# A dense stage worked in two token halves instead of one pass over 512 tokens

## The diff under test

All of the dense stage is done on two halves of 256 tokens (h = 0, 1). A fill now holds two pieces of 256 columns: gate and up of the same channels, or two channel blocks. Gate and up fills go through all six channel blocks of half 0 and then of half 1, then both down products follow; all 72 groups are spread over 54 of the 64 steps. The two halves of the residual and the norms, the transposes, time mixing, channel mixing, the shared expert and the logits follow each other step for step. The scans of half 1 start from the last column of half 0. The tanh and up results have four buffers in place of two, in other tensors.

```diff
-        th = flat(hB[:]).rearrange("p (k t) -> p k t", t=T)
-        ut = flat(z[:]).rearrange("p (k t) -> p k t", t=T)
+        H = T // 2
+        th = [pp[:, i // 2, 1 + H * (i % 2):1 + H * (i % 2 + 1)] for i in range(4)]
+        ut = [aa[:, i // 2, 1 + H * (i % 2):1 + H * (i % 2 + 1)] for i in range(4)]
...
+            order = [("T1", 0), ("T1", 1)] + [("GU", g) for g in range(NG)] + [("DOWN", 0)]
+            order += [("DOWN", 1), ("T2", 0), ("T2", 1)] + [(x, h) for h in range(2) for x in ("K", "V", "R")]
+            order += [("WO", 0), ("T3", 0), ("WO", 1)] + [("CK", q) for q in range(CKS)] + [("CR", 0), ("T3", 1)]
+            order += [("CK", q) for q in range(CKS, 2 * CKS)] + [("CV", 0), ("CR", 1), ("CV", 1)]
+            for h in range(2):
+                order += [("T4", h)] + [("S", h)] * shared + [("LG", h)]
+            return order + [("SD", h) for h in range(2)] * shared
...
-            DOWN_FROM, DOWN_AFTER = 28, 12
+            DENSE, DENSE_STEPS = 4 * NG + NT * NI, 54
+            GATE_AT = [FIRST + (4 * (g + 1) * DENSE_STEPS - 1) // DENSE for g in range(NG)]
+            A0_AT, B0_AT, C0_AT, A1_AT, T2_AT = 50, 54, 58, 60, 62
...
+                    def gate_up_product(g, part):
+                        h, m = divmod(g, NI)
+                        n = P if m < NI - 1 else ILAST
+                        up, k = divmod(part, 2)
+                        to = fill("GU", g) if part == 0 else bank(number["GU", g])
+                        ins = pe.matmul(to[0:n, H * up:H * up + H], (wgate, wup)[up][:, k, m * P:m * P + n], hT[:, k, cols(h)],
+                                        start=(k == 0), stop=(k == 1))
+                        if part == 3:
+                            ins.then_inc(*B_mm.up(1))
...
-                        if doB and s < 4 * NI:
-                            gate_up_product(s // 4, s % 4)
-                        elif doB and s >= DOWN_FROM:
-                            n = N_DOWN - DOWN_AFTER
-                            for i in range(n):
-                                if s == DOWN_FROM + i * (STEPS - DOWN_FROM) // n:
-                                    down_product(i)
+                        if doB:
+                            at = s - FIRST
+                            for i in range(DENSE):
+                                if at == i * DENSE_STEPS // DENSE:
+                                    dense_product(i)
+                            if s == T2_AT:
+                                transposed("T2", 0, hB, B_h.to(1))
...
-                    if doB:
-                        for i in range(N_DOWN - DOWN_AFTER, N_DOWN):
-                            down_product(i)
...
+                            if m == 1:
+                                transposed("T2", 1, hB, B_h.to(2))
+                            for at, stage, h in ((3, "K", 0), (3, "V", 0), (4, "R", 0), (5, "K", 1), (5, "V", 1), (6, "R", 1)):
+                                if m == at:
+                                    mixed(stage, h)
+                            for at, h in ((11, 0), (15, 1)):
+                                if m == at:
+                                    pe.wait_ge(*B_rwkv.to(h + 1))
+                                    tokens("WO", h, wkv[0], wo1, NC)
+                            if m == 13:
+                                transposed("T3", 0, hB, B_h.to(3))
...
+                        channel_keys(0)
+                        channel_receptance(0)
+                        transposed("T3", 1, hB, B_h.to(4))
...
+                        channel_keys(1)
+                        channel_values(0)
+                        channel_receptance(1)
+                        channel_values(1)
...
-                        if doC and m >= 3:
-                            put_rows(4 * (m - 3), 4 * (m - 2) if m < NI - 1 else NT * TOPK)
+                        if doC and g >= 4:
+                            put_rows(3 * (g - 4), 3 * (g - 3) if g < NG - 1 else NT * TOPK)
...
-                        if doB and s % 4 == 2 and s // 4 < NI:
-                            gate(s // 4)
+                        if doB:
+                            for g in range(NG):
+                                if s == GATE_AT[g]:
+                                    gate(g)
+                            if s == A0_AT:
+                                swiglu_out(0)
+                            if s == B0_AT:
+                                swiglu_add(0)
+                            if s == C0_AT:
+                                norm_twice(0)
+                            if s == A1_AT:
+                                swiglu_out(1)
...
+                        decays(0)
+                        decays(1)
+                        time_mixing(0)
+                        time_out(0)
+                        time_mixing(1)
+                        channel_mixtures(0)
```

More of the change, by code:

```diff
@@ new lines, in bank_order @@
+        def bank_order(dense, shared, last):
+            if last:
+                return [("S", 0), ("S", 1), ("SD", 0), ("SD", 1)]
+            if not dense:
+                return []
+            order = [("T1", 0), ("T1", 1)] + [("GU", g) for g in range(NG)] + [("DOWN", 0)]
+            order += [("DOWN", 1), ("T2", 0), ("T2", 1)] + [(x, h) for h in range(2) for x in ("K", "V", "R")]
+            order += [("WO", 0), ("T3", 0), ("WO", 1)] + [("CK", q) for q in range(CKS)] + [("CR", 0), ("T3", 1)]
+            order += [("CK", q) for q in range(CKS, 2 * CKS)] + [("CV", 0), ("CR", 1), ("CV", 1)]
+            for h in range(2):
+                order += [("T4", h)] + [("S", h)] * shared + [("LG", h)]
+            return order + [("SD", h) for h in range(2)] * shared
@@ L549, in _, with fill @@
                     if shared:
-                        sp.wait_ge(*B_sh.to(2))
-                        sp.dma_start(d["acc"][0][(B - 1 if last else bB) * T:((B - 1 if last else bB) + 1) * T]
-                                     .rearrange("(j p) c -> p j c", p=P), as_tokens(wkv[0])).then_inc(*B_out.up(16))
+                        row = (B - 1 if last else bB) * T
+                        for h in range(2):
+                            sp.wait_ge(*B_sh.to(h + 1))
+                            sp.dma_start(d["acc"][0][row + H * h:row + H * h + H].rearrange("(j p) c -> p j c", p=P),
+                                         aa[:, h, 1:T + 1].rearrange("p (j c) -> p j c", c=C)).then_inc(*B_out.up(16))
                     if last:
-                        sp.wait_ge(*B_out.to(16))
+                        sp.wait_ge(*B_out.to(32))
                 @block.tensor
                 def _(pe):
-                    def fill(n):
+                    def fill(*name):
+                        n = number[name]
                         if n >= 2:
-                            pe.wait_ge(*free[n - 2][0].to(free[n - 2][1]))
+                            by, count = read_off[order[n - 2]]
+                            pe.wait_ge(*by.to(count))
                         else:
@@ L579, in channels @@
[L579 to L584, removed]
-                        ins.then_inc(*B_mm.up(1))
[L587 to L620, removed]
+                    def transposed(stage, h, src, ready):
+                        pe.wait_ge(*ready)
+                        to = fill(stage, h)
+                        for k in range(NC):
+                            for j in range(2):
+                                ins = pe.transpose(to[:, H * k + j * P:H * k + (j + 1) * P], src[:, 2 * h + j, k * P:(k + 1) * P],
+                                                   ident[:])
+                        ins.then_inc(*B_mm.up(1))
@@ new lines, in down_product @@
+                    def down_product(h, i):
+                        j, k = divmod(i, NI)
+                        if i == 0:
+                            pe.wait_ge(*B_hid.to(NI * (h + 1)))
+                        to = fill("DOWN", h) if i == 0 else bank(number["DOWN", h])
+                        end, at = P if k < NI - 1 else ILAST, H * h + j * P
+                        ins = pe.matmul(to[:, j * C:(j + 1) * C], big[0:end, k, at:at + P], wdown[0:end, k, :],
+                                        start=(k == 0), stop=(k == NI - 1))
+                        if i == 2 * NI - 1:
+                            ins.then_inc(*B_mm.up(1))
@@ new lines, in dense_product, with channels @@
+                    def dense_product(i):
+                        if i < 4 * NG:
+                            gate_up_product(i // 4, i % 4)
+                        else:
+                            down_product(*divmod(i - 4 * NG, 2 * NI))
+                    def channels(h, name, w, outs, src):
+                        to = fill(*name)
+                        for at, c in enumerate(outs):
+                            for k in range(NC):
+                                ins = pe.matmul(to[:, H * at:H * at + H], w[:, k, c * P:(c + 1) * P], src[:, k, cols(h)],
+                                                start=(k == 0), stop=(k == NC - 1))
```

(66 more changed lines are left out.)

506 lines of the change are left out of this document (255 added, 251 removed).

## The program it belongs to

```python
x = x + ln(attention(ln(x)))      # 32 query heads, 8 key heads of 8 channels, causal
x = x + ln(swiglu(ln(x)))         # per token: (silu(g * gs) * (u * us)) @ down.T * ds, 704 inner
x = x + ln(rwkv(ln(x)))           # time mixing, then channel mixing
x = x + ln(experts(ln(x)))        # 32 experts, 6 per token, 96 slots each, and a shared one

def rwkv(x):
    h = layer_norm(x)
    hh = time_shift(h)                        # the token before; 0 ahead of the first
    k, v, sr = (mix of h, hh) @ Wk, @ Wv, sigmoid(@ Wr)
    x = x + (sr * scan_over_tokens(k, v)) @ Wo  # a running max and two running sums per channel
    g = layer_norm(x)
    gg = time_shift(g)
    kf = square(relu((mix of g, gg) @ Wck))   # 1024 wide
    return x + sigmoid((mix of g, gg) @ Wcr) * (kf @ Wcv)
```

## Where the time went without the edit

| | |
|---|---|
| time, median of 3 runs | 1198.51 us |
| the profiled execution | 1199.77 us, its span 1198.0 us |
| TensorE (PE) busy | 825.7 us, 69% of the span, 4364 matmuls |
| VectorE (DVE) busy | 692.4 us, 58% |
| GpSimd (POOL) busy | 416.4 us, 35% |
| ScalarE (ACT) busy | 365.8 us, 31% |
| granted TensorE clock, mean | 0.864 of full speed |

### Profiler output for the unedited kernel

One profiled execution on the slowest core, in us unless ns is written; L12 is line 12 of the kernel. 1 busy time (PEld: TensorE's weight loads), 2 busy tenths in 40 slices (PEclk: granted clock), 3 DMA queues, 4 the chain that ended last, 5 costly groups with the idle time before them and its releaser, 6 DMA issues. The chain is left out here.

```text
span 1198.0 us, 12343 instructions
## 1 busy us (share of the span) xinstructions
PE 825.7 (69%) x4364; PEld 463.9 (39%) x4364; DVE 692.4 (58%) x1392; ACT 365.8 (31%) x571; POOL 416.4 (35%) x507
## 2 busy tenths in 40 slices
PE   5266855988889788797978879677773358507820
PEld 2132323453346434443564444236332136305610
DVE  6393034797664789676558885744525842503426
ACT  2004820206822230483304128620310211203412
POOL 1002500206723136375211636721163112263743
PEclk9697986999999899898989999889886669658975
DMA  2793123000013101001120000020610000007875
GB/s 70 253 302 116 45 87 84 1 3 20 36 56 95 57 21 68 15 35 47 60 76 18 25 9 28 36 66 18 249 36 0 1 0 1 20 15 218 190 192 192
DMA packets 75686, 85.70 MB, mean 72 GB/s; under 512 B 15301, under 2 KB 60352, under 8 KB 75620
## 3 DMA queue, kind: packets, MB, share of 16 engines
q1 hardware_dynamic: 66568, 76.98, 20.2%
q0 software_dynamic: 8192, 6.74, 3.0%
q10 hardware_dynamic: 864, 1.18, 0.3%
HBM read 43.10 MB, written 42.92 MB: 72 GB/s over the span
## 5 line engine op out<-in xcount | busy, mean ns | idle before, releaser
L1086 DVE TENSOR_REDUCE negmax<-psum 128x2 f32<-128x256 f32 (+3 forms) x256 | 193.4, 816 | 27.7 <-PE psum L687 26.1
L955 POOL TENSOR_SCALAR_AFFINE_SELECT probs<-probs 128x256 f32<-128x256 f32 x256 | 143.1, 584 | 170.2 <-ACT probs L841 167.8
L841 ACT ACTIVATE probs<-psum 128x1024 f32<-128x1024 f32 x128 | 125.0, 1038 | 218.6 <-PE psum L698 217.9
L685 PE MATMUL psum<-kst,qst 128*128 128x128 bf16 (+3 forms) x512 | 119.1, 305 | 61.9 <-DMA qst<-probs 36.4
L938 POOL TENSOR_TENSOR rsB<-veB,mhalf 128x4 f32<-128x4 f32 (+1 forms) x32 | 27.4, 856 | 244.8 <-DVE veB L457 244.8
L971 POOL DMA_INDIRECT slots_d<-routed,idx x96 | 93.9, 978 | 47.6 <-issue 27.7
L718 PE MATMUL psum<-probs,vaug 128*32 128x512 f32 (+3 forms) x1024 | 86.5, 482 | 26.6 <-POOL probs L955 19.3
L687 PE MATMUL psum<-causal,identb 128*128 128x128 bf16 x512 | 99.3, 222 | 0.0
L685 PEld LDWEIGHTS psum<-kst,qst 128*128 128x128 bf16 x512 | 50.3, 99 | 123.6 <-issue 55.0
L698 PE MATMUL psum<-qst,kst 128*128 128x512 bf16 (+2 forms) x384 | 75.2, 327 | 23.8 <-ACT probs L841 14.9
L963 POOL TENSOR_TENSOR big<-big,z 128x512 f32<-128x512 f32 (+1 forms) x24 | 30.6, 1276 | 109.4 <-ACT z L827 70.4
(11 more groups left out here) (236 smaller groups left out, 1407.2 us busy)
## 6 DMA issues: line engine op xcount, KB each, us to landing
heads_d<-hout SPq DMA_DIRECT2D x32, 256.0 KB, 2.0
probs<-in_we SPq DMA_DIRECT2D x20, 384.0 KB, 6.5
acc_d<-x SPq DMA_DIRECT2D x3, 2176.0 KB, 17.1
qst<-probs SPq DMA_DIRECT2D x42, 128.0 KB
probs<-acc_d SPq DMA_DIRECT2D x7, 512.0 KB, 7.7
slots_d<-x SPq DMA_DIRECT2D x1, 3468.0 KB, 17.8
big<-slots_d SPq DMA_DIRECT2D x32, 96.4 KB, 5.2
kst<-probs SPq DMA_DIRECT2D x42, 64.0 KB
```

The source lines that it names most:

```text
L685: pe.matmul(psum[:, to, 0:(i + 1) * P], qst[:, j, i * P:(i + 1) * P], kst[:, par, j // 2, 0:(i + 1) * P], start=True, stop=True)
L841: act.activation(probs[:, at + par, 0:OWN], pflat[:, 1024 * par:1024 * par + OWN], ACT.Exp, scale=SCALE).then_inc(*sc_exp.up(1))
L955: pool.affine_select(out=blocks, in_=blocks, compare_op=ALU.is_ge, fill=0.0, base=0, pattern=[[0, 2], [1, P]], channel_multiplier=-1).then ...
L1086: dve.tensor_reduce(negmax[:, i, 2 * j:2 * j + 2], psum[:, to:to + 2, 0:(i + 1) * P], AX.X, ALU.max, negate=True).then_inc(*mx_rd.up(1))
```

## On the chip

The kernel now needs 7.5% more time.

The changed kernel took 1289.37 us (median of 4 runs, 1284.53 to 1294.81) against 1199.84 us of the kernel before (4 runs, 1196.69 to 1201.85): a ratio of 1.075, 95% interval 1.07 to 1.08. It is 7.5% slower. The profiled execution's span is 1282.8 us, its mean granted TensorE clock 0.834 where it was 0.864.

A forecast was written before the change was run, and what follows sets the result against it. TensorE was taken as the fuller engine in the maxima beside attention, a serial chain as the last batch's limit. 1198.5 + 15 - 27 - 30 gave about 1157 us, 8 times in 10 between 1132 and 1188.

The forecast's parts named there:

- The out-projection moved in among the score pairs: Beside attention, behind the pairs: out-projection and half the third transposes leave the tail, 9 us per iteration, 27 us won.
- The maxima, where 15 us were to be lost: Score-maxima stretch beside attention: TensorE, the fuller engine, gets 8.5 us more; some 5 should not fit, three times.
- 3.4 us per iteration for gate and up matmuls of half the columns: In the maxima: 24 matmuls of 706 ns become 48 of about 423 ns, 3.4 us more on TensorE.
- the twelve down matmuls: In the maxima: down matmuls that followed the maxima now stand among them, 5.1 us more on TensorE.
- The last batch, 30 us to be won: Last batch, alone: halves let engines overlap, 24 us won, plus 6 of the 30 us in which TensorE is full.
- half of two stretches: Last batch, around the third transposes and at the end: half of 49 us, 24, won by overlapping engines.
- The strongest way to end slower: VectorE gate waits 25 us, all 8.5 us on top 25, last batch's scatter wait 9, only 45 won: 1213 us.
- That the low clock of the last batch would rise: Last batch's two stretches: granted clock of 0.58 and 0.66 should rise too; nothing counted for it.

## Looking back

### Why the prediction was wrong

The forecast was 1157 us, 41 us faster; the kernel took 1289.4 us, 7.5% slower. The main cause of the outcome is the order in which the work stands in the engines' queues, not the work in halves: with every operation of the dense stage left halved and the order put back to that of the kernel before, as nearly as halves allow, the kernel took 1203.5 us, 0.9992 of the kernel before in the same rounds (0.9965 to 1.0018). The largest single wait was TensorE's at the out-projections among the score pairs, 42.3 us.

Changed piece by piece, one on top of the other, the 86 us came back as 15.5 us for the inverse deviation of the next batch's norm (a helper operation on GpSimd, made at score pair 2 in place of 6; the kernel before has it at 6 too, where its wait was 1.13 us), 39.4 us for the out-projections and third transposes (behind the score pairs, in the old order of what follows), and 30.9 us for the norms and the second down product (behind the search for the maxima) together with the fourth transposes. How much falls to each piece depends on that sequence: the out-projections alone, moved first and with a flaw in the order behind the pairs, gave back only 4.6 us. The kernel before itself took between 1199.8 and 1203.7 us in the rounds that these times come from, so that a difference of a few us says little.

Point by point. The three iterations beside attention are cut in four stretches: the search for the score maxima, the score pairs, the tail (up to attention's out-product) and the end (up to the next batch's first transposes).

- *The out-projection moved in among the score pairs, counted as a gain of 9 us per iteration in the tail.* This is the step that failed worst. The tails did become 17.2 us shorter over three iterations, and the ends behind them 10.7 us longer: there the second half's fourth transposes stood behind the first half's shared expert, and TensorE waited 7.8 us for it in each iteration (with the fourth transposes back ahead of the shared expert the ends took 71.8 us in place of 81.5). But the place that the out-projection was moved to was not priced. There TensorE waited for the recurrence, 6.9 and 7.2 us in each iteration (42.3 us in all), with the attention pairs queued behind it, and the pairs took 57.4 us more. The wait was built into the order: GpSimd makes a product that the recurrence needs at pair 11, VectorE has 6.3 us of work behind it, and TensorE comes to the first out-projection at pair 11 too. When VectorE's chain was made earlier by the inverse deviation at pair 2, the six waits stayed (45.6 us). I had read that TensorE idles at the end of the tail, and not when the out-projection's input is ready. Before the change the recurrence ended at 337.6 us in the first iteration and TensorE's last values product began at 338.0 us, so the whole recurrence was ready only when the pairs were over. VectorE's last operation of the recurrence and TensorE's product, the kernel before:

```profile
336.32 1.31 DVE L1172 SCALAR_TENSOR_TENSOR big<-big,wkv 128x1024 f32<-128x1024 f32 x1
```

```profile
338.04 2.36 PE L718 MATMUL psum<-probs,vaug 128*32 128x512 f32 x32 [2.98 <-POOL probs L955]
```

- *The maxima, where 15 us were to be lost.* The direction was right, the size was not: 38.5 us. The term counted TensorE's matmuls alone. The residual and the norms of the dense stage on VectorE, 8.8 us per iteration, had moved into the same loop, and I left them out. With these and the second down product moved back the loop became 33.9 us shorter. The other part of the term, 3.4 us per iteration for gate and up matmuls of half the columns, did not show: in that run all of them were still halved, and TensorE was busy for 176.5 us in the three loops, against 175.9 us before the change. The price was taken from the mean length of one matmul in the trace, which holds time that overlaps its neighbours: back to back, 32 channel-key matmuls of 256 columns took 7.13 us and 32 of 512 columns 14.16 us, nearly the same per column. The count was off as well: the trace records each of these matmuls twice, so that 48 gate and up records a batch became 96, not 24 became 48. That the twelve down matmuls (24 records) at 5.1 us came near the 5.93 us that they took before the change is luck, a count too small by half and a price about twice too high.
- *The last batch, 30 us to be won.* It won 6.7 us (196.0 to 189.3). The first half reached its out-projection 10.3 us sooner, but the second half's recurrence then stood in front of the channel keys: 6.2 us lost there, 1.3 in the channel stage, 4.0 won at the end. TensorE waited 14.6 and 10.7 us for the recurrences of the two halves, together about as long as the 24.7 us before. I had taken half of two stretches as overlap without asking which engine's chain would fill them. With the queues in the old order the last batch won 11.6 us.
- *The strongest way to end slower, 1213 us, by late gates, full matmul prices and scatter issues ahead of the second down product.* One of its three waits came: the second down product of the last batch waited 13.5 us for GpSimd where it was 6.7, but in a batch that became faster. VectorE's waits at the gates were 9.9 us in the three iterations and 8.1 before the change, not 25 us more. What decided, TensorE's queue among the pairs and VectorE's waits of 18.5 and 16.9 us for one inverse deviation, was not in it.
- *That the low clock of the last batch would rise.* Nothing was counted for it. Around the third transposes the granted clock was 0.58 (0.60 before, in the same cut) and at the end of the batch 0.63 (0.64). In the mean of the kernel it fell, from 0.864 to 0.834 of full speed, and from 0.93 to 0.81 in the pairs of the first iteration, where the new waits are.

### What to carry to other kernels

Work moved into another engine's idle time has two prices: the time that it takes there, and the wait for its input, which everything queued behind it shares. Before moving it, read from the trace when its last input is ready, follow that input over every queue that it passes (here GpSimd's, where a product that it needs stands behind the masks), and check that it is early by more than it can be delayed. And when one engine's chain is moved forward, walk the small helper operations that it calls on others: a 1.01 us operation placed for the old schedule held VectorE for 18.5 us.

### What the runs showed of the hardware that was not expected

A wait cost TensorE more than its length here. Windows of the changed kernel, the wait ahead of the first out-projection of the first iteration, and its eight matmuls as the trace records them, then their row in the timeline:

```profile
339.80:346.75 6.95, 0.06 (x1) 0.00 (x0) 6.24 (x5) 2.42 (x4) 2.90 (x5) 0.84 0.10 38
346.75:350.30 3.55, 3.55 (x8) 2.67 (x9) 0.00 (x0) 0.00 (x0) 0.00 (x0) 0.50 0.02 5
```

```profile
346.75 3.78 PE L642 MATMUL psum<-wo,big 128*128 128x256 f32 x8 [6.90 <-DVE big L1293]
```

After 6.9 us of idle time the granted clock is 0.50, which is the lower of the two levels, 1.2 GHz, and eight matmuls take 3.78 us. Later in the same iteration, in the stretch behind the score pairs, where the granted clock is 1.00, eight of the same shape (the receptance, L642 below) take 1.89 us. The Trainium skill, page "TensorE: Matmul & The Clock Gate", section "What's actually happening", says that the clock is gated to half unless the engine has been busy; the granted clock of 0.50 behind the wait agrees.

Halving the columns of float32 matmuls cost TensorE next to nothing where they run back to back (7.13 us for 32 of 256 columns, 14.16 us for 32 of 512), although each brings its own weight load: in the 7.13 us the loads were busy for 6.30 us, beside the matmuls. The timeline of the changed kernel, the window of these 32 matmuls there (weight loads are the second engine), then the timeline of the kernel before:

```profile
399.55 7.13 PE L632 MATMUL psum<-wkv,wck 128*128 128x256 f32 x32
...
413.42 1.89 PE L642 MATMUL psum<-wcr,wkv 128*128 128x256 f32 x8
```

```profile
399.55:406.68 7.13, 7.13 (x35) 6.30 (x35) 5.25 (x6) 4.15 (x7) 3.30 (x3) 1.00 0.01 2
```

```profile
359.01 14.16 PE L583 MATMUL psum<-wkv,wck 128*128 128x512 f32 x32
```

The same page, section "Step-by-step: what each phase is for", says that the weights of the next matmul load while the current one runs, and that matmuls themselves stay in program order. The trace agrees with both: the first by these numbers, the second by attention's last values product of the first iteration, which needs nothing of the out-projection and yet ran only behind it, after a wait of 7.17 us.
